# State-space scan by two halves of 512 tokens, both channel tiles in one instruction

## What was changed

The 32 pairs of state column and channel tile become 32 units of one state column and one half of the tokens (two batches of 256), with both channel tiles in one scan, product or row drive of 128 x 2 x 512. Units 0 to 15 take the first half, 16 to 31 the second. In 11 units, listed in ROW_UNITS, VectorE makes the drive from a row of B; in the other 21 it is turned by TensorE. All drives are written to PSUM, and delta u of the current half is kept in PSUM too. There are three buffers for decays and states, four for products and C rows. Input projection, convolution, projections and softplus run by halves; delta and delta u of the second half are finished on GpSimd during the first half's units. The first half of y leaves PSUM at unit 19 and is gated on GpSimd, and the last product is taken by VectorE in two parts. Loops over pairs are unrolled, and weight loads are issued between the units. Some small work of VectorE that stood behind the residual now stands between scans.

The diff, cut to its core (the removed lines are the functions shown above):

```diff
--- before.py
+++ after.py
...
+UNITS = 2 * DS
+ROW_UNITS = (0, 1, 2, 5, 9, 13, 18, 22, 26, 29, 31)
+TURNED_UNITS = tuple(i for i in range(UNITS) if i not in ROW_UNITS)
+FIRST_ROWS = sum(i < DS for i in ROW_UNITS)
+DECAYS, STATES, PRODUCTS, C_ROWS = 3, 3, 4, 4
...
+        decay_of = [decay[:, 0, :], decay[:, 1, :], xdbl_all[:]]
+        state_of = [state[:, 0, :], state[:, 1, :], drive[:, 0, :]]
+        rot_products = rot[:, 0:NG // 2].rearrange("p (k g) w c -> p k (g w c)", k=2)
+        product_of = [read[:, 0, :], read[:, 1, :], rot_products[:, 0, :], rot_products[:, 1, :]]
+        c_row_of = [c_rows[:, k // 2, (k % 2) * HALF:(k % 2 + 1) * HALF] for k in range(C_ROWS)]
+        b_row_of = [drive[:, 1, k * HALF:(k + 1) * HALF] for k in range(2)]
+        scaled_duT = [gate_z[:, k, :].rearrange("p (t d) -> p t d", d=DM) for k in range(2)]
...
+        xin_ps = [[ps[:, 2 * h + et, :] for et in range(KT)] for h in range(2)]
+        dt_ps = xin_ps
+        xdbl_ps, b_cols_ps = ps[0:2 * DS + DR, 6, :], ps[:, 7, 0:NT * DS]
         drive_ps = [banks(0, 2), banks(2, 2)]
...
+        y_ps, du_ps = ps[:, 4:6, :], ps[:, 6:8, :]
+        duT_ps = banks(6, 2).rearrange("p (t d) -> p t d", d=DM)
+        turned = [banks(6, 2).rearrange("p (t d) -> p t d", d=DM), banks(2, 2).rearrange("p (t d) -> p t d", d=DM)]
...
+            def save_bc(c):
+                sp.wait_ge(xdbl_copied, c + 1)
+                sp.dma_start(bc_saved_rows[:, c * HALF:(c + 1) * HALF], xdbl[0:2 * DS, c * HALF:(c + 1) * HALF]) \
+                  .then_inc(bc_saved, 16)
+            def saved_row(first, i):
+                n, tokens = first + i % DS, slice((i // DS) * HALF, (i // DS + 1) * HALF)
+                return bc_saved_rows[n:n + 1, tokens].to_broadcast([P, HALF])
+            def load_b(r):
+                if r >= 2:
+                    sp.wait_ge(row_drive_done, r - 1)
+                sp.dma_start(b_row_of[r % 2], saved_row(0, ROW_UNITS[r])).then_inc(b_loaded[r % 2], 16)
+            def load_c(i):
+                if i >= C_ROWS:
+                    sp.wait_ge(read_done, i + 1 - C_ROWS)
+                sp.dma_start(c_row_of[i % C_ROWS], saved_row(DS, i)).then_inc(c_loaded[i % C_ROWS], 16)
+            def load_expert(e, done):
+                sp.dma_start(gu_w[:, e], h["gu_w"][e].rearrange("(k p) f -> p k f", p=P)).then_inc(done, 16)
+                sp.dma_start(down_w[:, e], h["down_w"][e].rearrange("(k p) f -> p k f", p=P)).then_inc(done, 16)
+            save_bc(0)
             sp.wait_ge(bc_saved, 16)
...
+            save_bc(1)
+            for i in range(1, C_ROWS):
+                load_c(i)
+            sp.wait_ge(bc_saved, 32)
             sp.dma_start(router_w[:], h["router_w"].rearrange("(k p) e -> p k e", p=P)).then_inc(shared_w_loaded, 16)
...
+            for i in range(UNITS - 1):
+                if i in ROW_UNITS and ROW_UNITS.index(i) + 2 < len(ROW_UNITS):
+                    load_b(ROW_UNITS.index(i) + 2)
+                if i + C_ROWS < UNITS:
+                    load_c(i + C_ROWS)
...
+                pe.wait_ge(ctx_loaded[c], 32 - 16 * c)
+                for et in range(KT):
+                    mm(xin_ps[c][et], in_w[:, et * P:(et + 1) * P], ctxT[:, c * HALF:(c + 1) * HALF],
+                       start=True, stop=True).then_inc(xin_done, 1)
+            def project_x(c):
+                if c == 1:
+                    pe.wait_ge(xdbl_copied, 1)
+                for et in range(KT):
+                    pe.wait_ge(u_done, 2 * c + et + 1)
+                    ins = mm(xdbl_ps, xp_w[:, et, :], u[:, et, c * HALF:(c + 1) * HALF], start=(et == 0),
+                             stop=(et == 1))
+                ins.then_inc(xdbl_done, 1)
+            def project_dt(c):
+                pe.wait_ge(xdbl_copied, c + 1)
+                pe.wait_ge(conv_done, 2 * c + 2)
+                for et in range(KT):
+                    mm(dt_ps[c][et], dt_w[:, et * P:(et + 1) * P], xdbl[:, c * HALF:(c + 1) * HALF],
+                       start=True, stop=True).then_inc(dt_done, 1)
+            def turn_b(c):
+                for t in range(4 * c, 4 * c + 4):
+                    ins = nc.tensor.transpose(b_cols_ps[:, t * DS:(t + 1) * DS], xdbl[0:DS, t * P:(t + 1) * P],
+                                              ident[0:DS, 0:DS])
+                if c == 1:
+                    ins.then_inc(cols_turned, 1)
+            def begin_y(c):
+                if c == 1:
+                    pe.wait_ge(y_saved, 1)
...
+            def turn_du(c):
+                if c == 0:
+                    pe.wait_ge(cols_ready, 1)
+                else:
+                    pe.wait_ge(row_drive_done, FIRST_ROWS)
+                for et in range(KT):
+                    pe.wait_ge(du_done, et + 1 if c == 0 else 3)
+                    for t in range(4):
+                        ins = nc.tensor.transpose(duT_ps[:, t, et * P:(et + 1) * P],
+                                                  du[:, et, c * HALF + t * P:c * HALF + (t + 1) * P], ident)
+                ins.then_inc(cols_turned, 1)
+            def turn_drive(i):
+                turn = TURNED_UNITS.index(i)
+                pe.wait_ge(rows_ready, turn + 1)
+                pe.wait_ge(scan_done, i - 1)
+                for et in range(KT):
+                    for t in range(4):
+                        ins = nc.tensor.transpose(drive_ps[i % 2][:, et * HALF + t * P:et * HALF + (t + 1) * P],
+                                                  scaled_duT[turn % 2][:, t, et * P:(et + 1) * P], ident)
+                ins.then_inc(drive_turned, 1)
+            def add_y(i):
+                last = i % DS == DS - 1
+                if i < UNITS - 1:
+                    pe.wait_ge(read_done, i + 1)
+                for et in range(KT):
+                    if i == UNITS - 1:
+                        pe.wait_ge(last_read_done, et + 1)
+                    ins = mm(y_ps[:, et, :], ident, by_channel_tile(product_of[i % PRODUCTS])[:, et, :], start=False,
+                             stop=last, skip_group_check=True)
+                    if i == UNITS - 1:
+                        ins.then_inc(y_added, 1)
+                if i < UNITS - 1:
+                    ins.then_inc(y_added, 1)
...
+            begin_y(0)
+            turn_du(0)
+            for i in range(UNITS):
+                if i == ROW_UNITS[FIRST_ROWS - 1]:
+                    turn_du(1)
+                if i + 2 in TURNED_UNITS:
+                    turn_drive(i + 2)
+                if i == DS + 2:
+                    begin_y(1)
+                    add_y(DS)
+                elif i == DS + 3:
+                    add_y(DS + 1)
+                elif i == DS + 4:
+                    add_y(DS + 2)
+                    add_y(DS + 3)
+                elif i >= 1 and i != DS + 1:
+                    add_y(i - 1)
+            add_y(UNITS - 1)
+            for c in range(2):
                 for et in range(KT):
...
+                    pe.wait_ge(y_gated[c], et + 1)
+                    for t in range(4):
+                        ins = nc.tensor.transpose(turned[c][:, t, et * P:(et + 1) * P],
+                                                  u[:, et, c * HALF + t * P:c * HALF + (t + 1) * P], ident)
+                ins.then_inc(y_turned, 1)
...
+            for c in range(2):
+                for et in range(KT):
+                    act.wait_ge(xin_done, 2 * c + et + 1)
+                    nc.scalar.activation(delta[:, et, c * HALF:(c + 1) * HALF], xin_ps[c][et], ACT.Identity,
+                                         bias=conv_b[:, et, :], scale=tap_w[:, et, TAPS - 1:TAPS]) \
+                        .then_inc(tap0_done, 1)
+                if c == 0:
+                    act.wait_ge(angle_done, 1)
+                    nc.scalar.activation(angle[:], angle[:], ACT.Sin).then_inc(trig_done, 1)
+            def silu_u(c, et):
+                act.wait_ge(conv_done, 2 * c + et + 1)
+                nc.scalar.activation(u[:, et, c * HALF:(c + 1) * HALF], delta[:, et, c * HALF:(c + 1) * HALF],
+                                     ACT.Silu).then_inc(u_done, 1)
+            def magnitude(c, et):
+                act.wait_ge(dt_done, 2 * c + et + 1)
+                nc.scalar.activation(du[:, et, c * HALF:(c + 1) * HALF], dt_ps[c][et], ACT.Abs, bias=dt_b[:, et, :]) \
+                    .then_inc(abs_done, 1)
+            def log_part(c, et):
+                act.wait_ge(abs_done, 2 * c + et + 1)
+                part = du[:, et, c * HALF:(c + 1) * HALF]
+                own.then_wait(nc.scalar.activation(part, part, ACT.Exp, scale=-1.0))
+                nc.scalar.activation(part, part, ACT.Ln, bias=one_col[:]).then_inc(log_done, 1)
+            silu_u(0, 0)
+            silu_u(0, 1)
+            act.wait_ge(xdbl_done, 1)
+            nc.scalar.copy(xdbl[:, 0:HALF], xdbl_ps).then_inc(xdbl_copied, 1)
+            silu_u(1, 0)
+            magnitude(0, 0)
+            magnitude(0, 1)
+            silu_u(1, 1)
```

(193 more changed lines are left out.)

346 lines of the change are left out of this document (57 added, 289 removed).

## The program it belongs to

```python
def _L0_xattn_ref(hidden_states, z, in_proj_w, conv_w, conv_b, x_proj_w, dt_proj_w, dt_proj_b, A_log, D):
    ...
    u = silu(causal_conv4(in_proj(hidden_states)) + conv_b)
    dt_lo, Bm, Cm = split(x_proj(u))                       # 8, 16 and 16 columns
    delta = softplus(dt_proj(dt_lo) + dt_proj_b)
    A = -exp(A_log)
    def step(state, xs):                                   # over the 256 tokens of a batch
        d_t, B_t, C_t, u_t = xs
        state = state * exp(d_t[..., None] * A) + (d_t * u_t)[..., None] * B_t[:, None, :]
        return state, einsum('ben,bn->be', state, C_t)
    ...
    y = (ys + D * u) * silu(z)
x = x + _L0_xattn_ref(ctx_1024, _layernorm(x), ...)
x = x + _L0_ffn_ref(_layernorm(x), ...)
x = x + _L1_xattn_ref(_layernorm(x), ctx_1024, ...)
x = x + _L1_ffn_ref(_layernorm(x), ...)
```

## Where the time went without the edit

| what | value |
|---|---|
| time, median of 3 runs | 433.59 us (433.2 to 435.13) |
| the profiled execution's own time, its span | 436.71 us, 434.9 us |
| busy: PE, DVE, ACT, POOL | 372.9, 296.8, 241.5, 217.6 us |
| GpSimd products (L1534) into read, into rot | 16 of 3217 ns, 15 of 2921 ns in the mean |
| scans (L1193) state from PSUM | 15 of 2264 ns in the mean |
| c_rows in the chain that ended last | 6% of the span |
| loads of C rows: number, size, issue to landing | 16 of 512 KB, 3.8 us in the median |
| loads of B rows into drive | 8 of 512 KB, 4.9 us in the median |

### One profiled run, no edit

How to read it: one execution, slowest core, us unless ns; L and a number is a source line. 1 busy time by engine, 2 the same in 40 slices (tenths; PEclk the granted TensorE clock), 3 DMA queues, 4 the chain that set the end, 5 groups by cost and what they waited for, 6 DMA issues and landing times.

```text
span 434.9 us, 7300 instructions
## 1 busy us (share of the span) xinstructions
PE 372.9 (86%) x2252; PEld 215.9 (50%) x2252; DVE 296.8 (68%) x499; ACT 241.5 (56%) x439; POOL 217.6 (50%) x330
## 2 busy tenths in 40 slices
PE   5587587978886898899999489999999999899997
PEld 2034443444442433356657365555555555465477
DVE  2949999796988666324343888688888888417445
ACT  2565889879692062122221225788888888734111
POOL 0002589999999003788864065765555554210000
PEclk9766699999999899999999795899999999989999
DMA  6069913333432302332112300000000000000002
GB/s 189 0 198 373 324 58 137 145 144 109 132 112 99 126 2 97 82 87 62 52 48 95 134 2 0 2 3 2 0 0 0 0 0 2 0 2 2 0 26 72
DMA packets 18761, 31.72 MB, mean 73 GB/s; under 512 B 3883, under 2 KB 11731, under 8 KB 18739
## 3 DMA queue, kind: packets, MB, share of 16 engines
q1 hardware_dynamic: 17298, 27.51, 19.0%
q0 software_dynamic: 1440, 3.93, 3.2%
HBM read 27.25 MB, written 4.19 MB: 72 GB/s over the span
## 4 chain that ended last, share of the span: by engine, by line
PE 54%; DVE 12%; POOL 11%; issue 10%; DMA 8%; ACT 2%; SPq 0%; POOLq 0%; DVEq 0%; ACTq 0%
PE ps L746 8%; POOL rot L1534 7%; PE ps L625 6%; DMA c_rows<-bc_saved_rows 6%; PE ps L711 5%; POOL read L1534 4%; PE ps L699 4%; PE ps L732 3%; PE ps L722 3%; PE ps L834 3%; PE ps L858 3%; PE ps L643 3%; PE ps L579 3%; DVE delta L1160 2%; DVE stats L1130 2%
## 5 line engine op out<-in xcount | busy, mean ns | idle before, releaser
L1408 DVE TENSOR_REDUCE row_max<-ps 128x4 f32<-128x1024 f32 x64 | 78.0, 1221 | 22.4 <-PE ps L711 22.4
L1534 POOL TENSOR_TENSOR read<-state,c_rows 128x1024 f32<-128x1024 f32 x16 | 51.2, 3217 | 19.5 <-DVE state L1193 19.5
L1534 POOL TENSOR_TENSOR rot<-u,c_rows 128x1024 f32<-128x1024 f32 x15 | 43.6, 2921 | 6.0 <-DVE u L1193 5.7
L711 PE MATMUL ps<-turnedT 24*128 24x256 f32 x256 | 41.4, 367 | 1.7 <-DVE row_max L1408 0.7
L487 PE MATMUL ps<-rot,consts 128*128 128x512 f32 x64 | 32.4, 633 | 7.7 <-POOL rot L1534 7.7
L487 PE MATMUL ps<-read,consts 128*128 128x512 f32 x64 | 32.0, 623 | 6.4 <-POOL read L1534 6.2
L1193 DVE TENSOR_TENSOR_SCAN state<-decay,ps 128x1024 f32<-128x1024 f32 x15 | 33.4, 2264 | 5.5 <-PE ps L468 5.5
L732 PE MATMUL ps<-queryT,turnedT 26*128 26x256 f32 x256 | 33.3, 336 | 4.4 <-ACT drive L1066 1.3
L1066 ACT ACTIVATE state<-ps 128x1024 f32<-128x1024 f32 x32 | 32.8, 1025 | 4.9 <-PE ps L732 3.7
L1066 ACT ACTIVATE drive<-ps 128x1024 f32<-128x1024 f32 x32 | 32.8, 1025 | 4.5 <-PE ps L732 3.5
L711 PEld LDWEIGHTS ps<-turnedT 24*128 24x128 f32 x256 | 22.3, 193 | 20.8 <-issue 9.5
(11 more groups left out here) (225 smaller groups left out, 874.3 us busy)
## 6 DMA issues: line engine op xcount, KB each, us to landing
c_rows<-bc_saved_rows SPq DMA_DIRECT2D x16, 512.0 KB, 3.8
gu_w<-in_gu_w SPq DMA_DIRECT2D x9, 512.0 KB, 8.7
drive<-bc_saved_rows SPq DMA_DIRECT2D x8, 512.0 KB, 4.9
down_w<-in_down_w SPq DMA_DIRECT2D x9, 256.0 KB, 9.0
x_tok<-in_x SPq DMA_DIRECT2D x1, 1024.0 KB, 6.2
scaled_rows<-decay SPq DMA_DIRECT2D x4, 256.0 KB, 2.3
read<-routed_rows SPq DMA_DIRECT2D x4, 256.0 KB, 3.5
out<-x_tok SPq DMA_DIRECT2D x8, 128.0 KB, 1.7
```

The source lines that it names most:

```text
L711: ins = mm(ps[:, ROW_BANKS[g], j * L:(j + 1) * L], rowsT[rows_of(g, SPLIT), k, j * P:(j + 1) * P], keysT[rows_of(g, SPLIT), k, :], start=T ...
L1408: vec.tensor_reduce(row_max[:, k % 2, :, 2 * pair:2 * pair + 2].rearrange("p j g -> p g j"), ps[:, ROW_BANKS[2 * pair]:ROW_BANKS[2 * pair] ...
L1534: pl.tensor_tensor(products[k][:, et, :], states[k][:, et, :], c_rows[:, k, :], ALU.mult) \
```

## A guess before measuring

The prediction took a ring of VectorE, GpSimd and row loads as the bound; with scans at 94.5 us, first scan at 26 and tail 6.5, the residual ends near 127 instead of 151.6 us, hence 407 us, range 396 to 418.

## Timing with the edit

Change in run time: -4.8%.

The changed kernel takes 413.44 us (median of four runs, 411.68 to 416.41) against 433.59 us: a ratio of 0.9522, with a 95% interval of 0.9478 to 0.9565. The profiled execution spans 414.6 us against 434.9 us.

What follows compares the result with a forecast made beforehand.

Steps and rivals of the forecast that it cites:

- VectorE sets the pace of the scans: Scan stage: once waiting is removed, VectorE's 32 scans of 2.23 us and 11 row drives of 1.28 us take 85.5 us.
- Three to four buffers break the ring of VectorE, GpSimd and the row loads: Scan stage: these three bound the kernel where the change acts; deeper buffers remove their waiting; no separate time given.
- GpSimd's mean of 3.2 us: GpSimd's products before the change: 2.34 us when running freely; the 3.2 us mean was said to hold waits for C rows.
- the prediction's other reason: Scan stage: every scan and all but one row drive take one operand from PSUM, so mutual blocking with GpSimd nearly vanishes.
- SBUF-by-SBUF instructions that block each other with GpSimd nearly vanish: Scan stage: every scan and all but one row drive now take one operand from PSUM; no separate time given.
- About 4 us of small work between scans: Scan stage, VectorE: small work put between scans adds about 4 us to the 85.5 us of scans and drives.
- About 5 us of bubbles: Scan stage, VectorE: an estimated 5 us idle while the first units fill, giving 94.5 us against 105.4 before.
- First scan at 26 us, by overlap: Front: halves overlap convolution, projections and softplus, so the first scan starts at 26 us instead of 34.05.
- Tail of 6.5 us, later stages unchanged: Last scan to residual falls from 12.2 to about 6.5 us, half finished early, rest split; later stages keep their length.
- The rival, row loads of half length at 3.8 us that land one after another: Scan stage: 42 loads pace scans at about 5 us a unit; time near 470 us; chance of slower 0.03.
- The sum: Whole kernel: residual near 127 us instead of 151.6, about 25 to 28 us less, hence 407 us.

## Review

### Why the time fell by 20 us, and why 6 us less than forecast

**Main cause.** The 20 us come from three places: the front up to the first scan took 26.8 us instead of 34.05, the scan stage 97.7 instead of 105.4, and the tail from the last scan to the residual 6.1 instead of 12.2.

In the scan stage the cause is that VectorE's instructions with two operands in SBUF are nearly all gone. Before, GpSimd set the pace: it multiplied without a pause from 55.74 to 141.59 us, and two state columns, four products, took 12.2 to 12.3 us, where VectorE's own four scans and one drive are 10.2 us of work. Free, four products take 9.3 us; the rest is waiting for one row drive (about 1 us) and one scan whose drive lay in SBUF (about 2 us). VectorE met this as 5.5 us of waits for transposes, which TensorE takes up behind its additions of products, and 4.0 us for rows of B, whose loads stand in SyncE's queue behind loads that wait for GpSimd. With all drives and delta u in PSUM every product takes 2.35 to 2.38 us, and VectorE sets the pace. With delta u alone put back into SBUF, so that ten row drives had two SBUF operands again, the stage took 3.8 us more, half of its gain of 7.7, and the kernel 417.35 us. The drives of the scans were not put back into SBUF by themselves, so their part is read from the trace.

In the front the cause is the overlap of the halves, which a run without it showed (below). The tail's part is read from the lines alone: before, VectorE's last product took 3.18 us beside a product of GpSimd, and additions, gate and transposes of all 1024 tokens followed; after, it takes 1.29 us in two parts, the first half's y is complete by then, and its gate runs on GpSimd beside them.

**VectorE sets the pace of the scans: right.** The prediction took 32 scans at 2.23 us and 11 row drives at 1.28 us, 85.5 us. After the change the scans stand a little under 2.3 us in the records, with 0.07 us of overlap, the drives at 1.21 us, and the first drive lies ahead of the stage: together 82.4 us. VectorE is busy for 91.5 of the stage's 97.7 us, GpSimd for 78.2 and ScalarE for 86.6.

**Three to four buffers break the ring of VectorE, GpSimd and the row loads, each waiting for the others: wrong.** The ring was there, but the blocked products closed it, not a want of buffers. The prediction took two buffers before for fewer than three to four after, yet each of the two held a whole state column, as much as two units. There was room for the decays, states and products of four units and for two C rows of 1024 tokens; now it is three, three and four units and four rows of 512. The room did not grow. Nor was GpSimd's mean of 3.2 us a waiting for C rows, as the prediction says: it waited for VectorE. What the buffers are worth shows only in runs with half that room: with two for decays, states and products the stage took 6.9 us more, with two C rows 3.0 us more (and the tail 3.4), and with two of everything and delta u in SBUF 21 us more, 434.73 us for the kernel, against 433.73 us of the kernel before in the same session. So the new order needs about the room that was there; more room is not where the time went. That the forecast of the stage came out near all the same is owed to the prediction's other reason, which comes next.

**SBUF-by-SBUF instructions that block each other with GpSimd nearly vanish: right for scans and drives, missed for the small work.** Before, drives of two SBUF operands took 1.20 us when free and up to 3.42 us. With one operand in PSUM all ten of the stage took 1.21 us. The block works both ways: with delta u back in SBUF, a product that started 0.16 us after a drive took 3.25 us instead of 2.36. On GpSimd's side it was the larger cost, and the prediction put no time to it.

**About 4 us of small work between scans: the term that was mis-sized.** It came to 9.1 us. The change moved four tiny instructions of VectorE, all of whose data lie in SBUF, from places where GpSimd was idle to places between scans, where GpSimd multiplies all the time. Three of them waited for the end of a running product: 1.61, 2.38 and 1.70 us for copies and a product of 8 to 64 elements per partition that took 0.17 to 0.19 us before. At their free length the whole would have been about 3.9 us. The prediction had applied this block to scans and drives and not to these. With the three table copies put back behind the residual the scan stage shortened by 3.5 us; the time went to 411.5 us, which is inside the measured scatter.

The Trainium skill, "SBUF — State Buffer", section "SBUF: two separate sides", says that VectorE and GpSimd share one pair of ports under an exclusive lock, held for the whole instruction by the one that starts first, and that a VectorE instruction needs it if it has two SBUF inputs or runs in a two-port mode. The traces agree: scans and drives of two SBUF operands and the small copies block or are blocked (up to 3.45 us for a drive of 1.21), scans and drives with one operand in PSUM do not.

**About 5 us of bubbles: nearly right in size, wrong in place.** Idle time was 6.2 us, but not while the first units fill: 3.56 us of it is one gap ahead of unit 21. There TensorE starts the second half's y (3.32 us) and adds a product (2.18 us) ahead of the transposes that VectorE needs next; before that it had itself stood idle for 2.36 us, for a scaling that ScalarE did behind the copy of the first half's y.

**First scan at 26 us, by overlap: right.** It started at 26.84 us. With the second half's convolution and SiLU no longer overlapping the first half's projections it started at 36.09 us and the kernel took 421.92 us. Of those 9.25 us, 5.5 are the later start; 3.5 are TensorE at the lower of its two levels (a granted clock of 0.50, 1.2 GHz, from 15 to 25 us), to which it fell while it stood idle for 7.38 us. The prediction did not see this part. How much of it counts in the gain is not shown: in the kernel before the granted clock was 0.67 between 20 and 30 us, but in the changed kernel too it was 0.66 between 15 and 20 us.

The Trainium skill, "TensorE: Matmul & The Clock Gate", section "What's actually happening", says that the clock is set by how busy TensorE has been recently. That agrees with this case: with the wait the projection's four matmuls took 3.61 us, without it 1.88.

**Tail of 6.5 us, later stages unchanged: right.** 6.1 us, and 283.9 us against 283.3.

**The rival, row loads of half length at 3.8 us that land one after another: half of it came true.** A load of 256 KB still took 4.0 us from issue to landing. But with four C rows used in turn the loads overlapped the products, and in the changed kernel no product and no drive waited for a row. With two C rows only, the kernel took 421.23 us.

**The sum.** The prediction's own terms gave a residual at 127 us, 24.6 us less, hence 409 us; it then wrote "25 to 28 us less" and 407. The residual ended at 130.7 us. So 2 us of the miss are a number set past its own sum, 3.2 us the scan stage, 0.8 us the front, and the rest under a microsecond. In the stage the small work was 5.1 us and the idle time 1.2 us more than forecast, the scans and drives 3.1 us less; that these ran against each other is luck.

### What to carry to other kernels

Look first for the engine that works without a pause, and at what lengthens its instructions: here GpSimd's products took 1 or 2 us more whenever VectorE ran a drive or a scan of two SBUF operands as they were to start, and one operand in PSUM ended that. Before moving small work of VectorE into a gap, look at what GpSimd does there: a copy of 0.17 us whose data lie in SBUF waited up to 2.4 us for a running product. Compare buffers by what they hold and not by their number: two of a whole column were as much as four of a unit. A wait ahead of TensorE costs more than its length if the clock falls meanwhile: 5.5 us of later start became 9.25 us.

### What was not expected of the hardware

- The start of the scans moves by 2 us between profiles whose front is the same: 26.84 and 27.06 us where TensorE's granted clock was 0.66 and 0.74 between 15 and 20 us, and 24.97 to 25.38 us in the four where it was 1.00. This can be a part of the scatter of the timed runs (411.68 to 416.41 us); effects under 1% were therefore read from the stages.
- A row load spread over 128 partitions took 3.8 us for 512 KB before and 4.0 us for 256 KB after (medians; after the change weight loads were issued among them): halving the bytes saved nothing.
- Not every instruction whose data all lie in SBUF waits: four BATCH_NORM_STATS2 of 128x256 took 1.38 us together beside GpSimd's products, and eight took 2.70 us before, with GpSimd idle.
